# Expert tiles: where the first-layer weight gathers stand among the scatters of result rows

**Profile.** How to read it: one execution, slowest core, us unless ns; L and a number is a source line. 1 busy time by engine, 2 the same in 40 slices (tenths; PEclk the granted TensorE clock), 3 DMA queues, 4 the chain that set the end, 5 groups by cost and what they waited for, 6 DMA issues and landing times. The chain is left out here.

```text
span 2289.3 us, 37802 instructions; the slowest of 8 cores (2241.4 to 2289.3 us)
## 1 busy us (share of the span) xinstructions
PE 1859.6 (81%) x15673; PEld 856.6 (37%) x15742; DVE 824.0 (36%) x1855; ACT 1309.9 (57%) x1498; POOL 489.5 (21%) x476
## 2 busy tenths in 40 slices
PE   3467999999999999999988765530999889898852
PEld 2252332323323233233222223310666556565632
DVE  4654635546355463553622135450111110111111
ACT  4346999999999999999999912100221212222222
POOL 2001000010000100000000001122445554555553
PEclk9688999999999999999999976655899899999965
DMA  7333333344333444333323263399366663775534
GB/s 207 100 95 77 74 68 75 73 85 79 70 75 72 83 75 76 76 72 76 82 56 74 56 178 46 31 112 192 89 185 164 178 210 56 203 203 119 140 57 65
DMA packets 76057, 234.95 MB, mean 103 GB/s; under 512 B 31576, under 2 KB 44488, under 8 KB 65232
## 3 DMA queue, kind: packets, MB, share of 16 engines
q0 software_dynamic: 45360, 179.88, 35.9%
q1 hardware_dynamic: 30528, 52.68, 10.9%
HBM read 384.74 MB, written 104.28 MB: 214 GB/s over the span
## 5 line engine op out<-in xcount | busy, mean ns | idle before, releaser
L558 ACT ACTIVATE arena<-PB,arena 128x1024 bf16<-128x1024 f32 x1024 | 1059.6, 1148 | 90.9 <-PE PB L465 83.8
L1172 ACT ACTIVATE arena<-PB,arena 128x256 bf16<-128x256 f32 x368 | 148.4, 477 | 597.9 <-issue 404.0
L465 PE MATMUL PB<-arena 64*128 64x512 bf16 x2048 | 400.5, 388 | 46.7 <-ACT arena L558 32.1
L477 PE MATMUL PB<-arena 128*64 128x512 bf16 x2048 | 411.1, 403 | 8.5 <-DVE arena L699 7.7
L1113 PE MATMUL PB<-arena 128*128 128x0 bf16 x2944 | 277.2, 244 | 76.1 <-issue 58.5
L1113 PEld LDWEIGHTS PB<-arena 128*128 128x128 bf16 x2944 | 233.7, 101 | 118.2 <-issue 79.9
L1088 PE MATMUL PB<-arena 128*128 128x0 bf16 x1472 | 268.3, 335 | 4.9 <-issue 4.8
L381 PE MATMUL PB<-arena 128*64 128x512 bf16 x1536 | 259.2, 390 | 0.7 <-DVE arena L619 0.7
L465 PEld LDWEIGHTS PB<-arena 64*128 64x128 bf16 x2048 | 98.1, 93 | 405.1 <-issue 212.6
L477 PEld LDWEIGHTS PB<-arena 128*64 128x64 bf16 x2048 | 109.6, 106 | 234.2 <-issue 224.2
L1390 DVE COPY arena<-PB 128x1024 bf16<-128x1024 bf16 x46 | 31.8, 691 | 445.8 <-PE PB L1071 401.7
(11 more groups left out here) (149 smaller groups left out, 1510.6 us busy)
## 6 DMA issues: line engine op xcount, KB each, us to landing
w1b<-w1t POOLq DMA_DIRECT2D x32, 1024.0 KB, 8.7
w2b<-w2t POOLq DMA_DIRECT2D x32, 1024.0 KB, 9.0
arena<-x_roll SPq DMA_DIRECT2D x48, 512.0 KB, 8.2
arena<-arena SPq DMA_DIRECT2D x384, 32.0 KB, 1.9
out<-arena SPq DMA_DIRECT2D x16, 512.0 KB
arena<-wqk POOLq DMA_DIRECT2D x8, 512.0 KB, 11.5
x2d<-arena SPq DMA_DIRECT2D x16, 256.0 KB
arena<-wv POOLq DMA_DIRECT2D x4, 512.0 KB, 7.0
```

The costliest lines, as they stand in the source:

```text
L465: r = e.matmul(pb[(n % 2) * 2 + hp], a_k[p % 2][hp * 64:(hp + 1) * 64, j * 128:(j + 1) * 128], a_q[p % 2][hp * 64:(hp + 1) * 64, c * 512:( ...
L477: r = e.matmul(pb[4][hp * 64:hp * 64 + 64, :], a_v[p // 2 % 2][:, v0 + hp * 64:v0 + hp * 64 + 64], a_p[:, (n % NP) * 1024 + hp * 512:(n % ...
L558: e.activation(out=a_p[:, (n % NP) * 1024:(n % NP + 1) * 1024], in_=PB[:, (n % 2) * 1024:(n % 2 + 1) * 1024], func=AF.Exp, bias=s_bias[:, ...
L1172: r = e.activation(out=e_h[t % 2][:, hf * TS:(hf + 1) * TS], in_=pb[(8 * t + n) % 3][:, hh * TS:(hh + 1) * TS], func=AF.Relu, bias=e_b1[t ...
```

**Old kernel.**

| what | value |
|---|---|
| time, median of 3 runs (lowest, highest) | 2285.34 us (2271.11 to 2300.23) |
| the profiled execution: its time, its span | 2291.18 us, 2289.3 us |
| spans of the 8 cores | 2241.4 to 2289.3 us |
| mean granted TensorE clock of the cores | 0.899 to 0.906 |
| busy: TensorE, ScalarE, VectorE, GpSimd | 81%, 57%, 36%, 21% of the span |
| GpSimd's weight gathers, first layer and second | 92 and 92, 93.1 and 91.6 us |
| DMA | 234.95 MB, mean 103 GB/s |

**Reference program.**

```python
x = x + attention(layernorm(x))              # 16 heads of 64
xt = layernorm(x).reshape(-1, 1024)
w, idx = top_k(xt @ Wg.T + bg, 2);  w = softmax(w, axis=1)
h = relu(einsum('td,ehd->eth', xt, W1) + b1[:, None, :])     # 8 x 2048 x 1024
y = einsum('eth,eoh->eto', h, W2) + b2[:, None, :]
comb = (one_hot(idx, 8) * w[..., None]).sum(axis=1)
out = x + einsum('eto,te->to', y, comb).reshape(x.shape)
```

**Change tried.** The four gathers of first-layer weights stand together in front of both scatters; before, two stood between the scatters and two behind them.

```diff
                     if t + 1 < NT:
                         x_g(t + 1)
                         b1_g(t + 1)
+                    for q in range(4):
+                        w_g(4 * t + q + NR, e_w1, w1b, m1_q, w1_in)
                     if t:
                         scatter(t - 1, 0)
-                    for q in range(2):
-                        w_g(4 * t + q + NR, e_w1, w1b, m1_q, w1_in)
-                    if t:
                         scatter(t - 1, 1)
-                    for q in range(2, 4):
-                        w_g(4 * t + q + NR, e_w1, w1b, m1_q, w1_in)
                     if t + 2 < NT:
                         list_g(t + 2)
                     for q in range(4):
```

**After the run.** New time over old: 1.029, so slower.

The kernel after takes 2354.89 us (median of 4 runs, 2343.76 to 2401.04) where before takes 2282.55 (2271.11 to 2300.23): ratio 1.029, 95% interval 1.019 to 1.039. Beside other runs of before, on the chip of the experiments, the same kernel gave 1.030 (1.022 to 1.038).

The account below looks back on a forecast made before the run. The prediction took TensorE, nearly gapless in the expert tiles, to set the time, except in the last short tiles, which GpSimd paces. Adding 12 + 9, about 20 us, to 2285 gave 2304 us, range 2278 to 2332.

Parts of the forecast that it names:

- GpSimd's list gather goes out about 10 us later: Where the expert changes, in the shown stretch: the second scatter, and so tile t+2's list gather, leaves about 10 us later.
- In full tiles the slack takes the delay: Full expert tiles: existing slack absorbs the later gathers, so no time is added there.
- Three stalls grow by 4 us each, 12 us: TensorE's three token-row stalls, 13.2 us together, each grow about 4 us, half the delay being hidden behind second-layer weights: 12 us.
- 9 us for GpSimd's pace: Last, short tiles, paced by GpSimd: the exposed wait between scatters costs 2.5 us in each of three or four, about 9 us.
- The first scatter stands in the queue behind all four weight gathers: At a change of expert, the first scatter also queues behind four weight gathers; part of the 10 us lateness estimate.
- the sum: Expert tiles: 12 us of longer token-row stalls plus 9 us in the last short tiles, about 20 us on 2285.
- the strongest way to the other side: All seven changes of expert stall by the full 10 us: about 2355 us, slower by 3%; slower by over 2% had 0.13.

**Why the prediction was wrong.**

The change put all four first-layer weight gathers of a tile in front of both scatters of result rows. The forecast was 2304 us (2278 to 2332), no change by 2%; measured were 2355 us, a ratio of 1.029 (1.019 to 1.039).

**The main cause.** The second scatter may go out only when the first has landed, 7 us or more. Before, two first-layer gathers were issued in that time. Now nothing is, and the wait begins only at the end of the first layer, because the gathers in front of it wait for TensorE there. GpSimd issues in program order, so everything behind it is late: the tile list by 9 to 10 us (on the slowest core 14.0 instead of 4.2 us behind the end of TensorE's first layer). TensorE then loses time in two ways: it waits for the next token rows, and on the four cores that set the time its first layer gets longer. That the empty wait is the cause is shown by two orders that put gathers back into the wait. With the list and two second-layer gathers between the scatters, and the four first-layer gathers left in front, the kernel took 2279 and 2287 us beside 2284 to 2316 of before; with two first-layer gathers in front and two between, 0.9985 of before (0.994 to 1.003). The changed kernel itself was 1.030 beside the same runs of before.

**"GpSimd's list gather goes out about 10 us later": right.** It was 9 to 10 us, and the direction of the time was right, too.

**"In full tiles the slack takes the delay": the step that failed.** The forecast put full tiles at nothing, and no row was read for the slack. On the slowest core seventeen tiles that wait for no token rows took 32.6 us more, the largest part of the 53.2 that its expert tiles lost; the thirteen full or nearly full ones took 22.9 of them. GpSimd's wait for TensorE in front of second-layer gathers was 117.6 us in all, 5 us a tile, less than a delay of 9 us. After the change 15.9 us are left: in most tiles GpSimd is no longer paced by the second layer but by the end of the first, by the empty wait behind it and by its own issues, and the token gather leaves as soon as the issues allow, 7.6 us behind the list.

**"Three stalls grow by 4 us each, 12 us": mis-sized.** On the slowest core, token-row waits behind the first tile grew from 13.2 us in three to 50.4 us in five. Three of the five lie in the tiles that stalled before (13.6, 12.8 and 1.6 us instead of 5.4, 3.7 and 4.3), so those tiles took 18.7 us longer, not 12. Two lie in the last tiles (11.5 and 11.1 us), where the forecast had 9 us for GpSimd's pace; the last three tiles took only 2.0 us more, because their first layers shrank from 46.1 to 15.3 us in all. The forecast halved the delay because the rows land behind second-layer weights anyway; but those weights' gathers stand behind the same wait.

**"The first scatter stands in the queue behind all four weight gathers": true, and nearly free.** From scatter to scatter it was 8.3 us on average before and 8.7 after. With no weights moved in either kernel, the order still cost about 50 us. The traffic decides how much of the loss is a wait for token rows: on the four cores of a die whose matmuls run without gaps, these waits grew by 53 us with weights moved and by 24 without, and the expert tiles by 52 and 19.

**What the sum left out.** Only the slowest core was read. Cores 0 to 3 had ten to twelve waits for token rows behind the first tile's, not three, and these doubled from 54.5 to 107.1 us, their whole loss. Cores 4 to 7, which set the time, added 36.7 us of waits for token rows to a loss of 60.2, and most of the rest is a longer first layer: gaps between matmuls went from 51.8 to 60.4 us, and TensorE's busy time grew by 13.3 us. All of these 13.3 are the clock: TensorE was busy at a granted clock of 0.5 (1.2 of 2.4 GHz) for 98.8 us instead of 71.1. The sum had no term for it. The longer first layer is tied to the order by the runs. On the die with gaps, the gaps were 63.0 us when the changed kernel ran again, and 34.5 and 50.3 with the wait filled in the two ways; with no weights moved, the change took them from 50.0 to 86.4. How GpSimd's late issues slow TensorE's matmuls on one die was not settled.

**The other side.** The sentence on the strongest way to the other side named 2355 us, all seven changes of expert stalling by 10 us. The number came true by luck, not the way: the loss is spread over full and short tiles, and over the first layer.

**What to carry to other kernels.**

An engine that issues in program order is a resource with a budget for each tile: add up its issues and those waits that nothing fills, and compare with the period of the engine that it feeds. Its waits for that engine are its slack, and they stand in the list of waits; a move that empties a wait must be paid from them. Two DMAs of which one waits for the other should have something between them to issue. Here that decided more than where the pair stands: with all four weight gathers in front of the first scatter and other gathers behind it, the kernel took the time of before (2279 and 2287 us).

**What the runs showed of the hardware.**

- A weight gather whose indices all point out of bounds, so that nothing is moved, takes GpSimd as long as one of 1 MB: 1.0 us and 0.27 to 0.30 us to the next. An accumulating scatter of 128 rows of 4 KB takes 1.6 us to issue, and with no weights moved the next one starts 6.9 to 7.9 us after its start (core 0).
- The same program runs its first layer differently on the two dies. In the kernel after, a full tile's first layer was at most 14.1 us on cores 0 and 1, even with 11 GpSimd issues during it. On cores 5 and 7 it was 14.1 to 14.4 us in five tiles with 6 to 8 issues during it, 18.1 to 20.4 in four others with 7 or 8, and 18.1 to 22.1 in thirteen with 9 to 13. On core 7 the first layers of short tiles were 13.1 to 15.9 us with 8 to 10 issues and 5.1 us in the last three tiles, with 2 or 3. A longer layer also catches more issues, so this is a coincidence in time, not a cause shown. Which die has the gaps changed from the first traces (cores 4 to 7) to the experiments (cores 0 to 3).
- TensorE's granted clock fell in a long wait and behind matmuls that came in drops. On core 7 of the kernel after, TensorE waited for token rows for 12.8 us up to 2016.7; the clock was 0.5 (1.2 GHz) from 2008.6 to 2022.3, and 1.0 (2.4 GHz) before and after. On cores 4 to 7 it was at 0.5 for 189 us of the expert tiles instead of 124.
